# Weighing the values in a graph-attention kernel: three 256-column matmuls in place of a 512 and a 256

### Which function is being tuned?

```python
def _gat_layer(x, W, adj):              # x [2048, 256], W [256, 512], adj [2048, 2048] of 0 and 1
    Wh, Ws = jnp.split(x @ W, 2, axis=-1)
    a = jax.nn.softmax(Wh @ Ws.T, axis=-1) * adj
    return jax.nn.leaky_relu(a @ Wh + x, 0.01)

y = x
for l in range(2):
    y = _gat_layer(y, W_stack[l], adj)
out = layernorm(x + y)                  # over the last axis, eps 1e-5
```

### Which lines change?

All row tiles are weighed as the last one of a layer was: three 256-column matmuls into one half of the bank. The scaling on ScalarE and the adding on GpSimd with their two tiles and two semaphores are taken out, and VectorE's last operation reads x where it read their sum.

```diff
 # tensor, weigh
-                    def with_lo():
-                        nc.tensor.matmul(bank[:, 0:D], lo, wh[:, rows, 0:D], start=False, stop=False)
-
-                    if isinstance(t, int) and t == T - 1:
-                        nc.tensor.matmul(bank[:, 0:D], hi, wh[:, rows, 0:D], start=first, stop=False)
-                        nc.tensor.matmul(bank[:, 0:D], hi, wh[:, rows, D:2 * D], start=False, stop=False)
-                        mm = nc.tensor.matmul(bank[:, 0:D], lo, wh[:, rows, 0:D], start=False, stop=final)
-                        continue
-                    if final:
-                        with_lo()
-                    mm = nc.tensor.matmul(bank, hi, wh[:, rows, :], start=first, stop=final)
-                    if not final:
-                        with_lo()
+                    nc.tensor.matmul(bank[:, 0:D], hi, wh[:, rows, 0:D], start=first, stop=False)
+                    nc.tensor.matmul(bank[:, 0:D], hi, wh[:, rows, D:2 * D], start=False, stop=False)
+                    mm = nc.tensor.matmul(bank[:, 0:D], lo, wh[:, rows, 0:D], start=False, stop=final)
 # vector, add_values
-                if isinstance(t, int) and t == T - 1:
-                    dve.wait_ge(pv_ready, l * T + t + 1)
-                    dve.wait_ge(inv_sum_ready, l * T + t + 1)
-                    rest = x_all[:, l, t, :]
-                else:
-                    dve.wait_ge(pv_res_ready, l * (T - 1) + t + 1)
-                    rest = pv_res[:, b, :]
+                dve.wait_ge(pv_ready, l * T + t + 1)
+                dve.wait_ge(inv_sum_ready, l * T + t + 1)
                 nc.vector.scalar_tensor_tensor(out=pv_sum[:, b, :], in0=pv_bank(t)[:, 0:D],
-                                               scalar=inv_sum[:, b:b + 1], in1=rest,
+                                               scalar=inv_sum[:, b:b + 1], in1=x_all[:, l, t, :],
                                                op0=ALU.mult, op1=ALU.add).then_inc(pv_sum_ready, 1)
 # scalar: scale_pv_lo and its calls are gone
-                nc.scalar.activation(pv_lo[:, b, :], pv[:, D:2 * D], ACT.Copy,
-                                     scale=inv_sum[:, b:b + 1]).then_inc(pv_lo_ready, 1)
 # gpsimd: add_x and its calls are gone
-                nc.gpsimd.tensor_tensor(pv_res[:, b, :], pv_lo[:, b, :], x_all[:, l, t, :],
-                                        ALU.add).then_inc(pv_res_ready, 1)
```

More of the change, by code:

```diff
@@ L94, in gat_resnorm_kernel @@
         inv_sum = sb("inv_sum", [P, 2])
-        pv_lo = sb("pv_lo", [P, 2, D])
-        pv_res = sb("pv_res", [P, 2, D])
         pv_sum = sb("pv_sum", [P, 2, D])
@@ L145, in gat_resnorm_kernel @@
         pv_ready = sem("pv_ready")
-        pv_lo_ready = sem("pv_lo_ready")
-        pv_res_ready = sem("pv_res_ready")
         pv_sum_ready = sem("pv_sum_ready")
@@ L243, in copy_keys_lo @@
                                       ).then_inc(keys_lo_ready, 1)
-            def add_x(l, t, b):
-                pool.wait_ge(pv_lo_ready, l * (T - 1) + t + 1)
-                nc.gpsimd.tensor_tensor(pv_res[:, b, :], pv_lo[:, b, :], x_all[:, l, t, :],
-                                        ALU.add).then_inc(pv_res_ready, 1)
             def add_resid(t, b, reuse):
@@ L274, in _ @@
                 if not last:
[L275 to L278, removed]
                     copy_keys_lo(l + 1, 0, 0)
@@ L282, in _ @@
                     for t in range(4):
-                        add_x(l, t, t % 2)
                         if t:
@@ L288, in _ @@
                         for b in range(2):
-                            add_x(l, 2 * u + b, b)
                             inverse_std(2 * u + b - 1, 1 - b)
                             add_resid(2 * u + b, b, True)
-                    add_x(l, T - 2, 0)
                     inverse_std(T - 3, 1)
@@ L388, in _ @@
                         s = 2 * u + b
-                        scale_pv_lo(l, s - 2, b)
                         for q in range(Q):
@@ L394, in _ @@
                 probsT_round(l, T - 1, 1)
-                scale_pv_lo(l, T - 2, 0)
                 probsT_round(l, T - 1, 2)
```

### What did one profiled run look like?

How to read it: one execution, slowest core, us unless ns; L and a number is a source line. 1 busy time by engine, 2 the same in 40 slices (tenths; PEclk the granted TensorE clock), 3 DMA queues, 4 the chain that set the end, 5 groups by cost and what they waited for, 6 DMA issues and landing times.

```text
span 483.9 us, 8427 instructions
## 1 busy us (share of the span) xinstructions
PE 473.5 (98%) x2740; PEld 412.2 (85%) x2740; DVE 372.7 (77%) x779; ACT 206.9 (43%) x517; POOL 58.6 (12%) x117
## 2 busy tenths in 40 slices
PE   7999999999999999999999999999999999999995
PEld 6988888888888888888999888888888888888884
DVE  4868777777777877777688687878888888888784
ACT  5822444444333444443666244333344443444451
POOL 1300000000000000000022001111111111111103
PEclk9999999999999999999999999999999999999998
DMA  8302021222222222222200022222222222222100
GB/s 290 145 1 81 16 87 78 87 87 87 87 87 87 87 87 87 87 88 87 86 4 1 1 87 89 98 98 98 87 98 98 98 98 98 98 80 72 56 12 33
DMA packets 9586, 39.03 MB, mean 81 GB/s; under 512 B 864, under 2 KB 4960, under 8 KB 5472
## 3 DMA queue, kind: packets, MB, share of 16 engines
q1 hardware_dynamic: 9568, 38.80, 22.4%
HBM read 36.70 MB, written 2.10 MB: 80 GB/s over the span
## 4 chain that ended last, share of the span: by engine, by line
PE 95%; DMA 2%; DVE 1%; issue 0%; SPq 0%; ACT 0%; POOLq 0%; DVEq 0%; POOL 0%
PE pv L779 23%; PE scores L734 12%; PE scores L730 12%; PE scores L732 12%; PE pv L770 12%; PE tp L753 12%; DMA x_all<-in_x_dram 2%; PE tp L668 1%; PE scores L705 1%; PE scores L707 1%; PE scores L706 1%; PE tp L721 1%; PE tp L722 1%; PE tp L723 1%; PE scores L773 1%; PE scores L775 1%
## 5 line engine op out<-in xcount | busy, mean ns | idle before, releaser
L779 PE MATMUL pv<-wh,probsT_hi 128*128 128x512 f32 x480 | 177.8, 407 | 0.0
L336 ACT CAST probsT_hi<-tp 128x512 fp32r<-128x512 f32 x128 | 72.0, 588 | 199.9 <-PE tp L753 199.9
L770 PE MATMUL pv<-wh,probsT_lo 128*128 128x256 f32 x480 | 129.9, 281 | 0.0
L487 DVE TENSOR_TENSOR probsT_lo<-tp,probsT_hi 128x512 fp32r<-128x512 f32 x128 | 85.5, 689 | 43.6 <-ACT probsT_hi L336 43.1
L779 PEld LDWEIGHTS pv<-wh,probsT_hi 128*128 128x128 f32 x480 | 90.2, 188 | 17.2
L730 PE MATMUL scores<-keys_hi,yT_hi 128*128 128x512 f32 x256 | 102.5, 400 | 0.0
L464 DVE TENSOR_REDUCE bank_max<-scores 128x1 f32<-128x512 f32 x128 | 85.5, 687 | 21.4 <-PE scores L734 21.4
L734 PE MATMUL scores<-keys_hi,yT_lo 128*128 128x512 f32 x256 | 100.2, 391 | 0.0
L732 PE MATMUL scores<-keys_lo,yT_hi 128*128 128x512 f32 x256 | 99.8, 390 | 0.0
L342 ACT ACTIVATE probs<-scores,neg_max 128x512 f32<-128x512 f32 x128 | 86.5, 696 | 22.7 <-DVE neg_max L469 22.7
L770 PEld LDWEIGHTS pv<-wh,probsT_lo 128*128 128x128 f32 x480 | 91.0, 190 | 1.2
(11 more groups left out here) (87 smaller groups left out, 418.1 us busy)
## 6 DMA issues: line engine op xcount, KB each, us to landing
adj_sb<-in_adj_dram SPq DMA_DIRECT2D x32, 1024.0 KB, 4.8
out_dram<-normed SPq DMA_DIRECT2D x16, 128.0 KB, 1.7
x_all<-in_x_dram SPq DMA_DIRECT2D x1, 1408.0 KB, 9.0
w_raw<-in_L_gnn_W_stack_dram SPq DMA_DIRECT2D x2, 512.0 KB, 6.8
x_all<-in_x_dram SPq DMA_DIRECT2D x1, 384.0 KB, 4.4
x_all<-in_x_dram SPq DMA_DIRECT2D x2, 128.0 KB, 2.1
```

Of the source, the lines that this page charges most:

```text
L336: nc.scalar.copy(probsT_hi[:, q, :], tp[:, BANK_OF_GROUP[q], :]).then_inc(probsT_hi_ready, 1)
L487: nc.vector.tensor_tensor(probsT_lo[:, q, :], tp[:, BANK_OF_GROUP[q], :], probsT_hi[:, q, :].bitcast(F32), ALU.subtract).then_inc(probsT_s ...
L770: nc.tensor.matmul(bank[:, 0:D], lo, wh[:, rows, 0:D], start=False, stop=False)
L779: mm = nc.tensor.matmul(bank, hi, wh[:, rows, :], start=first, stop=final)
```

### How fast was the old version?

| | |
|---|---|
| time, median of 3 runs (us) | 485.5 (485.39 to 485.56) |
| span of the profiled execution (us) | 483.9 |
| TensorE busy, matmuls (us) | 473.5 (98%), 2740 matmuls |
| TensorE weight loads (us) | 412.2 (85%), 2740 loads |
| VectorE busy (us) | 372.7 (77%) |
| ScalarE busy (us) | 206.9 (43%) |
| GpSimd busy (us) | 58.6 (12%) |
| mean granted TensorE clock | 0.997 |
| TensorE's share of the chain that ended last | 95% |

### Did it help?

New time over old: 1.0087, so slower.

The changed kernel took 489.78 us (489.27 to 489.89, 4 runs) against 485.53 us: 4.25 us more, a ratio of 1.0087 with a 95% interval of 1.0072 to 1.0101. The prediction was 490.3 us. The span of the profiled execution is 487.9 us against 483.9 us.

What follows compares the result with a forecast made beforehand. TensorE was taken to bound the kernel. To the 485.53 us before, the split was to add 5.0 us, with at most a few tenths back: 490.3 us, between 488.8 and 491.4 us, chance 0.93 of slower by over 0.2%.

Steps and rivals of the forecast that it cites:

- TensorE is the limit, so only its spacing counts: In the steady stretches TensorE is busy throughout, 185.00 of 185.00 and 186.00 of 186.00 us; matmul start intervals sum to the time.
- The split costs 480 x (358 - 347.5) = 5.0 us: At 480 (row tile, chunk) places, three 256-column matmuls take 358 ns against 347.5 ns a pair: 5.0 us more.
- The third load is hidden in part, but each start costs a little beyond its columns: At each split place, the third weight load runs partly beside matmuls; each start adds a little, within 358 against 347.5 ns.
- The freed work on ScalarE and GpSimd is off the path: Removing 30 scalings (14.3 us), 30 adds (22.4 us) and VectorE's 19.2 us wait for the adds shortens nothing on the path.
- the few tenths that might have come back at the turn of the layers: At the turn of the layers, the removed scaling and adding would give back at most a few tenths of a us.

### Why was the prediction right, and which step of it failed?

The main cause: each of the 480 places (one chunk of 128 rows, weighed for one row tile) now has a third matmul with its own load of 128 weight columns, and three such loads with 256 columns streamed beside each take 360 ns, where the pair of 512 and 256 columns took 351 ns on average (347.5 and 354 ns in two steps that follow each other). It came to 4.25 us (485.53 to 489.78 us). With the weights of the second matmul cut from 128 to 64 columns, and all starts and streamed columns left, the kernel took 485.68 us against 485.62 us before the change: the whole loss is gone.

- *TensorE is the limit, so only its spacing counts.* Right. It was busy for 187.00 of 187.00 us and 188.00 of 188.00 us in the steady stretches after the change. A step, the work on one row tile, went from 12.850 to 12.987 us, and 30 x 0.137 = 4.1 us.
- *The split costs 480 x (358 - 347.5) = 5.0 us.* Right in kind, and too large by a fifth. The term measured 8.6 ns a place, not 10.5. The 358 ns were right within 2 ns (360 ns after), but the 347.5 ns of the pair came from one stretch in the shorter of two alternating steps; in the longer one pairs start 354 ns apart. The time came out near the forecast because both spacings had been read from the trace, and not because their reason was known.
- *The third load is hidden in part, but each start costs a little beyond its columns.* This step failed: it put the price on the start. Three starts with one load halved cost no more than two, at 350 ns a place. With a second load halved as well the kernel took 485.49 us against 485.50 us before the change. That fits loads that share one path and count as a sum: three whole ones at 120 ns each are 360 ns, and below that something else sets about 350 ns. Lengthening each stream by 8 columns under whole loads cost 1.5 us, where columns that set the interval would have cost 5.1 us, an estimate for 8 columns at 2.4 GHz.
- *The freed work on ScalarE and GpSimd is off the path.* Right. With it removed and the pairs put back the kernel took 485.82 us against 485.62 us, 1.0003 (0.9994 to 1.0013); the few tenths that might have come back at the turn of the layers were not seen. With it kept and only the 512-column matmul split, the kernel took 489.88 us.

The Trainium skill, on the page "TensorE: Matmul & The Clock Gate", section "Back-to-back issue gap", says that in a stream of loads and matmuls the spacing is set by both; the trace agrees, with 360 ns a place under three loads of 128 columns and 350 ns when one has 64. The figures of the same section of the Trainium skill for a matmul by itself, 518 cycles for 512 columns and 262 for 256, would make the three 6 cycles longer than the pair, by an estimate 480 x 2.5 ns = 1.2 us; the measured 4.25 us decide. The Trainium skill, on the same page, section "LDWEIGHTS (loading the stationary operand)", has a load take its columns over 1.2 GHz, 107 ns for 128 by an estimate; in this trace the loads follow each other every 120 ns.

What stays open: the load as the reason, rather than another effect of a matmul with 64 weight columns, is the best supported reading and not settled in every number. A matmul of 64 weight columns also writes half the rows of the bank, and the run with 264 streamed columns and one load halved took 493.77 us, 2.5 us more than with 264 columns and whole loads. Nor do all loads of 128 columns stand 120 ns apart: eight transposes in a row, each with its own load of 128 columns, take 0.87 us, 109 ns each. What sets the 350 ns, and why pairs take 347.5 ns in one step and 354 ns in the next, wasn't found.

### What carries over to other kernels?

A split of a wide matmul into narrow ones under the same weights is not free although the columns stay the same: in this kernel each matmul brings its own load, which a 512-column stream beside a 256-column one covers (351 ns a place) and three 256-column streams in a row don't quite (360 ns). Count loads beside columns when TensorE is busy throughout, and take the spacing of both forms from start times, averaged over whole steps, two that follow each other at least, rather than from one stretch. Work taken off engines that TensorE doesn't wait for bought nothing: with 36.7 us of it gone from ScalarE and GpSimd and the pairs kept, the time was 485.82 us against 485.62 us.

### What was not expected of the hardware?

A second matmul with 64 contraction rows between matmuls of 128 made the kernel 1.65 times as long, 797.15 us: in its trace the load of a matmul with another number of rows than the one before begins only with its own matmul, and a place takes 740 ns in place of 360 ns at the same granted clock of 1.00. A part of the whole is the clock, whose mean over the profiled execution was 0.847. The Trainium skill, "TensorE: Matmul & The Clock Gate", section "Part 3: Packing small matmuls — row/col tiling", has a load pulled ahead of running matmuls when its row group doesn't conflict with theirs or when it goes to a background weight buffer, and then says from traces that loads overlap running matmuls only when the row groups differ. Here loads of all 128 rows overlapped running matmuls of all 128 rows throughout (in the changed kernel a load and the matmul before its own both begin at 302.34 us), so the second, narrower statement doesn't hold for this kernel; it was the change of the row count that ended the overlap.
